# Experts of a decoder layer on routed rows, in 40 tiles of 128, instead of on all tokens

## The diff under test

Each token is copied only to the two experts that it is routed to. The tokens, as pairs of float16 high and low rows, are scattered by 32 indirect DMAs from GpSimd (24 for the first 12 batches, 8 for the last 4) to a table in DRAM, sorted by expert and padded to tiles of 128 rows: 26 tiles for the first 12 batches and 14 for the rest. The positions are counted with matmuls on the 0/1 choices, and the table is cleared by two DMAs in phase 9. Routing of the first 12 batches moves from phase 15 to phase 14. For each tile, the rows are loaded and turned by TensorE (2 matmuls), ScalarE copies them, TensorE makes gate and up (24 matmuls of 128 columns) and down (12 of 128 columns), the results are stored to DRAM, and 32 indirect DMAs of GpSimd gather them back by token; VectorE scales them by the routing weights and adds. Which expert a tile belongs to is known only at run time, so VectorE reads its number and copies that expert's weights (128 x 3072 float16) to one of four fixed buffers for each tile. The weights of all experts are loaded and split by GpSimd during phases 2 to 7, 13 and 14 (high parts too, formerly ScalarE's) and stay in SBUF. The work of all engines for the tiles is unrolled.

```diff
+    EARLY = TB - 1
+    SPLIT = EARLY * BPB
+    BLOCKS = (slice(0, SPLIT), slice(SPLIT, B))
+    SIZES = (SPLIT, B - SPLIT)
+    SLOTS = [(2 * N * n + E * (P - 1)) // P for n in SIZES]
+    FULL = [-(-N * n // P) for n in SIZES]
+    TILES = [(g, i) for g in range(2) for i in range(SLOTS[g])]
+    NT = len(TILES)
+    RESIDENT = E - 2
...
+    def staged(batch):
+
+        if not isinstance(batch[0], int):
+            return num(batch) - 2
+        p = num(batch)
+        return p - 2 if 2 <= p < 2 + RESIDENT else p - (B - 3) + RESIDENT if B - 3 <= p < B - 1 else None
...
+        W_all = sb("W_all", [P, E, 2, 3, HID], F16, whole)
...
+                if isinstance(batch[0], int) and num(batch) == CLEAR_AT:
+                    sp.wait_ge(consts_done, 1)
+                    for g in range(2):
+                        sp.dma_start(rows_dram[g].rearrange("(p k) c -> p k c", p=P), repeat(zero[:, :], P, SLOTS[g]))                          .then_inc(rows_zeroed, 16)
...
+            def load_rows(i):
+
+                g, k = TILES[i]
+                if k == 0:
+                    sp.wait_ge(rows_out[g], 16 * 2 * SIZES[g])
+                if i >= XS:
+                    sp.wait_ge(rows_turned, i - XS + 1)
+                sp.dma_start(xt[i % XS][:, :], rows_dram[g][P * k:P * k + P, :]).then_inc(xt_in[i % XS], 16)
+
+            def store_rows(i):
+
+                g, k = TILES[i]
+                sp.wait_ge(eo_copied, i + 1)
+                sp.dma_start(eo_dram[g][P * k:P * k + P, :], eo[i % HS][:, :]).then_inc(eo_stored[i % HS], 16)
...
+            def scatter(g, b, c):
+
+                n = b - SPLIT * g
+                rows = XB1[:, n, :] if g else XB0[:, n, :]
+                nc.gpsimd.indirect_dma_start(out=rows_dram[g][:, :],
+                                             out_offset=bass.IndirectOffsetOnAxis(ap=slot[:, c, b:b + 1], axis=0),
+                                             in_=rows, in_offset=None).then_inc(rows_out[g], 16)
+
+            def gather(g, b, c):
+
+                nc.gpsimd.indirect_dma_start(out=G[:, b, c, :], out_offset=None, in_=eo_dram[g][:, :],
+                                             in_offset=bass.IndirectOffsetOnAxis(ap=slot[:, c, b:b + 1], axis=0))\
+                  .then_inc(gathered[b // BPB], 16)
+
+            def split_weights(e):
+
+                pool.wait_ge(wst_in, 16 * 3 * (e + 1))
+                for i in range(3):
+                    dst = W_all[:, e] if isinstance(e, int) else W_all[:, bass.ds(e, 1)].rearrange("p o a i h -> p (o a) i h")
+                    nc.gpsimd.tensor_copy(dst[:, 0, i, :], wst[:, i, :])
+                    pool.drain()
+                    nc.gpsimd.tensor_tensor(dst[:, 1, i, :], wst[:, i, :], dst[:, 0, i, :], ALU.subtract).then_inc(w_split, 1)
...
+                if here == B - 2:
+                    for k in range(EARLY):
+                        low_rows(k)
+                    pool.wait_ge(rows_lo, EARLY)
+                    pool.wait_ge(rows_zeroed, 32)
+                    pool.wait_ge(placed, 1)
+                    for b in range(SPLIT // 3):
+                        for c in range(2):
+                            scatter(0, b, c)
...
+                if here == B - 1:
+                    for b in range(SPLIT // 3, SPLIT):
+                        for c in range(2):
+                            scatter(0, b, c)
...
+            routed = [(b, c) for b in range(SPLIT, B) for c in range(2)]
+            back = [(b, c) for b in range(SPLIT) for c in range(2)]
+            for i in range(NT):
+                low_hidden(i)
+                if POOL_AT.get(i) == "Y":
+                    gate_values(last_batch)
+                if POOL_AT.get(i) == "N":
+                    token_moments(2 + 2 * TB, BLOCKS[1])
+                if POOL_AT.get(i) == "B":
+                    low_rows(EARLY)
+                k = i - SCATTER_FROM
+                if k == 0:
+                    pool.wait_ge(rows_lo, TB)
+                    pool.wait_ge(placed, 2)
+                if 0 <= k < len(routed):
+                    scatter(1, *routed[k])
+                k = i - GATHER_FROM
+                if k == 0:
+                    for j in range(HS):
+                        pool.wait_ge(eo_stored[j], 16 * len(range(j, SLOTS[0], HS)))
+                if 0 <= k:
+                    for b, c in back[2 * k:2 * k + 2]:
+                        gather(0, b, c)
+            for b, c in back[2 * (NT - GATHER_FROM):]:
+                gather(0, b, c)
+            for j in range(HS):
+                pool.wait_ge(eo_stored[j], 16 * len(range(j, NT, HS)))
+            for b, c in routed:
+                gather(1, b, c)
+            for k in range(TB):
+                token_moments(3 + 2 * TB + k, block_at(k))
...
+            def split_rows(i):
+
+                act.wait_ge(rows_turned, i + 1)
+                if i >= 3:
+                    act.wait_ge(up_filled, i - 2)
+                nc.scalar.activation(xT[i % 3][:, :], PS[:, 4, 2 * P * (i % 2):2 * P * (i % 2) + 2 * P], ACT.Copy)\
+                  .then_inc(rows_split, 1)
+
+            def silu(i):
+
+                act.wait_ge(gate_filled, i + 1)
+                if i >= 2:
+                    act.wait_ge(h_done, i - 1)
+                nc.scalar.activation(sg[i % 2][:, :], PS[:, 2 * (i % 2), :], ACT.Silu).then_inc(silu_done, 1)
+
+            def high_hidden(i):
+
+                act.wait_ge(h_done, i + 1)
+                if i >= HS:
+                    act.wait_ge(d_done, i - HS + 1)
                 nc.scalar.activation(hhi[i % HS][:, :], hh[i % HS][:, :], ACT.Copy).then_inc(hhi_done, 1)
...
+            def copy_out(i):
+
+                act.wait_ge(d_done, i + 1)
+                if i >= HS:
+                    act.wait_ge(eo_stored[i % HS], 16 * (i // HS))
+                nc.scalar.activation(eo[i % HS][:, :], PS[:, 5, D * (i % HS):D * (i % HS) + D], ACT.Copy).then_inc(eo_copied, 1)
...
+            def copy_weights(i):
+
+                if i == 0:
+                    dve.wait_ge(w_split, 3 * E)
+                    dve.wait_ge(scored, STEPS * (B - 1))
+                    dve.wait_ge(qs_done, B)
+                if i == HS - 1:
+                    dve.wait_ge(pv_done, KT * B)
+                if i >= HS:
+                    dve.wait_ge(d_done, i - HS + 1)
+                e = dve.value_load(expert_of[0:1, i:i + 1], min_val=0, max_val=E - 1)
+                nc.vector.tensor_copy(wcur[i % HS][:, :, :, :].rearrange("p a i h -> p (a i h)"),
+                                      W_all[:, bass.ds(e, 1)].rearrange("p o a i h -> p (o a i h)")).then_inc(w_copied, 1)
+
+            def hidden(i):
+
+                dve.wait_ge(silu_done, i + 1)
+                dve.wait_ge(up_filled, i + 1)
+                if i >= HS:
+                    dve.wait_ge(hlo_done, i - HS + 1)
+                nc.vector.tensor_tensor(hh[i % HS][:, :], sg[i % 2][:, :], PS[:, 2 * (i % 2) + 1, :], ALU.mult)\
                   .then_inc(h_done, 1)
...
+            copy_weights(0)
+            copy_weights(1)
             copy_values(last_batch)
...
+            for i in range(NT):
+                hidden(i)
+                if i + 2 < NT:
+                    copy_weights(i + 2)
...
+            def turn_rows(i):
+
+                pe.wait_ge(xt_in[i % XS], 16 * (i // XS + 1))
                 if i == 0:
                     pe.wait_ge(mx_reduced, UNITS * B)
                 else:
+                    pe.wait_ge(rows_split, i)
+                for part in range(2):
+                    at = 2 * P * (i % 2) + P * part
+                    ins = nc.tensor.matmul(PS[:, 4, at:at + P], xt[i % XS][:, P * part:P * part + P], ident16[:, :],
+                                           start=True, stop=True)
+                ins.then_inc(rows_turned, 1)
+
+            def up(i):
+
+                pe.wait_ge(rows_split, i + 1)
+                pe.wait_ge(w_copied, i + 1)
+                if i >= 2:
+                    pe.wait_ge(h_done, i - 1)
+                w, x = wcur[i % HS], xT[i % 3]
+                for m, filled in enumerate((gate_filled, up_filled)):
+                    for c in range(HC):
+                        hid = slice(P * c, P * c + P)
+                        ins = split_product(PS[:, 2 * (i % 2) + m, hid], w[:, 0, m, hid], w[:, 1, m, hid],
+                                            x[:, 0:P], x[:, P:2 * P], True)
+                    ins.then_inc(filled, 1)
+
+            def down(i):
+
+                pe.wait_ge(hlo_done, i + 1)
+                if i:
+                    pe.wait_ge(eo_copied, i)
+                w, dst = wcur[i % HS], PS[:, 5, D * (i % HS):D * (i % HS) + D]
+                for c in range(HC):
+                    hid = slice(P * c, P * c + P)
+                    nc.tensor.matmul(dst, hhi[i % HS][:, hid], w[:, 0, 2, hid], start=(c == 0), stop=False, skip_group_check=True)
```

(113 more changed lines are left out.)

600 lines of the change are left out of this document (229 added, 371 removed).

## What the kernel has to compute

```python
flat_x = x.reshape(-1, C)                       # 1600 x 128
logits = flat_x @ Wr
top_vals, top_idx = jax.lax.top_k(logits, 2)
rw = jax.nn.softmax(top_vals, axis=-1)
combine = jnp.sum(rw[..., None] * jax.nn.one_hot(top_idx, 8), axis=1)
g = jnp.einsum('nc,ech->neh', flat_x, Wg)
u = jnp.einsum('nc,ech->neh', flat_x, Wu)
h = jax.nn.silu(g) * u
eo = jnp.einsum('neh,ehc->nec', h, Wd) * 12 ** -0.5
out = jnp.einsum('ne,nec->nc', combine, eo)
# then: x = layernorm(x + out)
```

## The kernel as it stood

| | before |
|---|---|
| median of 3 executions | 1010.27 us (1008.44 to 1010.7) |
| the profiled execution | 1006.73 us, span 1005.0 us |
| PE / DVE / ACT / POOL busy | 828.0 / 696.3 / 617.9 / 558.6 us |
| share of the chain that ended last: PE, DVE, issue, POOL | 45%, 18%, 14%, 12% |
| expert matmuls, first and last | about 740 us to about 975 us |

### Profiler output for the unedited kernel

One profiled execution on the slowest core, in us unless ns is written; L12 is line 12 of the kernel. 1 busy time (PEld: TensorE's weight loads), 2 busy tenths in 40 slices (PEclk: granted clock), 3 DMA queues, 4 the chain that ended last, 5 costly groups with the idle time before them and its releaser, 6 DMA issues.

```text
span 1005.0 us, 22287 instructions
## 1 busy us (share of the span) xinstructions
PE 828.0 (82%) x7829; PEld 425.1 (42%) x7829; DVE 696.3 (69%) x1444; ACT 617.9 (61%) x1072; POOL 558.6 (56%) x753
## 2 busy tenths in 40 slices
PE   6656487888898888888988889888877889998892
PEld 3644233444344444434444444444433444444451
DVE  5569757777777887777777787776655655556644
ACT  3221113887787787777778778777775556666661
POOL 5776702656745755565564674622145466666664
PEclk9657566999999999999999999999999999999997
DMA  5000254152352353254245237312010211101001
GB/s 135 30 0 2 70 86 102 32 91 61 59 105 56 65 90 74 62 74 87 57 67 98 54 57 125 73 45 47 1 52 1 90 39 66 64 33 63 33 1 34
DMA packets 30361, 59.86 MB, mean 60 GB/s; under 512 B 4307, under 2 KB 14267, under 8 KB 30275
## 3 DMA queue, kind: packets, MB, share of 16 engines
q1 hardware_dynamic: 30274, 58.66, 27.4%
HBM read 45.13 MB, written 13.52 MB: 58 GB/s over the span
## 4 chain that ended last, share of the span: by engine, by line
PE 45%; DVE 18%; issue 14%; POOL 12%; ACT 3%; DVEq 3%; POOLq 2%; DMA 2%; SPq 1%; ACTq 0%
PE PS L1521 13%; PE PS L1488 11%; DVE mxs L1231 10%; POOL hlo L752 7%; PE PS L1347 4%; PE PS L1504 4%; PE PS L1349 3%; PE PS L1348 3%; PE PS L1360 2%; POOL wlo L744 1%; PE PS L1410 1%; DVE xe L1267 1%; POOL tsm L569 1%; DVEq L1234 1%; PE PS L1481 1%
## 5 line engine op out<-in xcount | busy, mean ns | idle before, releaser
L1231 DVE TENSOR_REDUCE mxs<-PS 128x1 f32<-128x481 f32 (+1 forms) x624 | 381.7, 651 | 123.3 <-PE PS L1488 113.1
L872 ACT ACTIVATE pr<-PS 128x800 f32<-128x800 f32 (+1 forms) x384 | 310.2, 837 | 94.9 <-PE PS L1504 93.2
L1488 PE MATMUL PS<-khi,qbd 64*128 64x481 f16 (+1 forms) x576 | 190.2, 382 | 64.0 <-DVE mxs L1231 60.4
L752 POOL TENSOR_TENSOR hlo<-hh,hhi 128x400 f16<-128x400 f32 x128 | 126.6, 998 | 96.0 <-ACT hhi L934 95.9
L1521 PE MATMUL PS<-pr,vs 128*18 128x200 f32 x3072 | 168.5, 337 | 1.6 <-issue 0.9
L1504 PE MATMUL PS<-qs,ks 57*128 57x200 f16 x1536 | 162.7, 250 | 6.2 <-ACT pr L872 6.2
L1281 DVE TENSOR_TENSOR hh<-sg,PS 128x400 f32<-128x400 f32 x128 | 72.4, 568 | 95.1 <-ACT sg L941 91.5
L662 POOL TENSOR_TENSOR xlo<-exact,xhi 128x512 f16<-128x512 f32 (+1 forms) x48 | 52.7, 1099 | 131.7 <-ACT exact L795 131.7
L1488 PEld LDWEIGHTS PS<-khi,qbd 64*128 64x128 f16 x576 | 52.0, 93 | 165.9 <-DVE mxs L1231 126.9
L671 POOL TENSOR_TENSOR klo<-exact,khi 128x361 f16<-128x361 f32 x64 | 55.8, 874 | 90.7 <-ACT exact L803 90.7
L1521 PEld LDWEIGHTS PS<-pr,vs 128*18 128x18 f32 x3072 | 71.1, 97 | 58.6 <-issue 26.0
(11 more groups left out here) (219 smaller groups left out, 1570.8 us busy)
## 6 DMA issues: line engine op xcount, KB each, us to landing
ks<-k_dram SPq DMA_DIRECT2D x192, 90.2 KB
ct<-in_ctx SPq DMA_DIRECT2D x16, 704.0 KB
k_dram<-khi SPq DMA_DIRECT2D x16, 361.0 KB, 2.9
k_dram<-klo SPq DMA_DIRECT2D x16, 361.0 KB, 3.5
cb<-comb SPq DMA_DIRECT2D x6, 800.0 KB, 4.3
wst<-in_L_ffn_Wg SPq DMA_DIRECT2D x8, 256.0 KB, 2.8
wst<-in_L_ffn_Wu SPq DMA_DIRECT2D x8, 256.0 KB, 3.2
wst<-in_L_ffn_Wd SPq DMA_DIRECT2D x8, 256.0 KB, 4.2
```

The lines of the kernel that those rows point to most:

```text
L752: nc.gpsimd.tensor_tensor(hlo[i % HS][:, :], hh[i % HS][:, :], hhi[i % HS][:, :], ALU.subtract)\
L872: nc.scalar.activation(pr[u % 4][0:w, :, :, :].rearrange("p g h q -> p g (h q)"), score[h][0:w], ACT.Exp, scale=SCALE).then_inc(exp_done, 1)
L1231: nc.vector.reduce_max(mxs[s][:, tile, c:c + 1], mxp[unit_slot(s, unit)][:, 0:CHW[c]], AXL.X)\
L1488: nc.tensor.matmul(dst, rows, khi[s][half, keys], start=True, stop=True).then_inc(mx_filled, 1)
```

## Expected

It took matmul columns to bound the old expert stage and all engines to be near 2 to 4 us a tile after; 740 + 8 (attention) + 132 (tiles) + 44 (end) = 924 us, predicted as 925 us, between 885 and 980 us.

## Measured

Change in run time: -6.2%.

| | before | after |
|---|---|---|
| median | 1009.36 us | 947.11 us (943.54 to 948.56, 4 runs) |
| ratio to before, 95% interval | 1 | 0.9379 (0.9348 to 0.9409) |
| profiled span | 1005.0 us | 945.7 us |
| first hh of the experts starts | 740.7 us | 771.1 us |
| last hh starts | 983.1 us | 898.2 us |

What follows compares the result with a forecast made beforehand.

Steps and rivals of the forecast that it cites:

- Matmul columns bound the stage: Expert stage before: 128 units of 9 x 400 matmul columns, about 192 us plus waits, of about 235 us.
- 3.3 us a tile: Expert stage after: all engines near 2 to 4 us a tile, taken as 3.3 us, 132 us for 40 tiles.
- The bound of 2.0 us for TensorE: Expert tiles: 38 matmuls of 128 columns need 2.0 us at the same column rate, 3.8 us if weight loads no longer hide.
- The copy takes 1.3 us, or 2.7 us at the rate of one element: VectorE's weight copy per tile: 1.3 us if float16 moves in pairs, 2.7 us if not.
- 740 us plus 8: Time before the expert stage: 740 us, plus 8 us in attention for weight splits, scatters and clearing, most fitting on GpSimd.
- The end takes 44 us: End of the kernel: 30 us before, growing to 44 us with eight gathers at 1 us each and 6 us for landing.
- The way to a slower kernel: Rival: one-element copy and gathers make a tile 5.5 us, attention loses 20 us, total 1030 us; chance of slower 0.10.

## Review

### Why the prediction was right, and where it was not

The forecast was 925 us, between 885 and 980 us, and faster. The kernel took 947 us against 1009 us.

**The main cause.** The expert stage has less of everything. Only two of eight experts are computed for a token, so matmul columns fall from 192 to 81 us (at 2.4 GHz) and element columns from 51,200 to 20,480, and the scaling of tokens for each expert goes. From the first to the last hh the stage fell from 242.4 to 127.1 us. When the kernel before was cut to these amounts of matmul and element-wise columns, with all its units and waits kept, it took 908.5 us instead of 1010.2 us, and its stage 147.7 us. That 95 of the stage's 115 us can be had so shows that the amount of work is the cause. The remaining 20 us of the stage were not isolated; fewer, larger steps, the missing scaling of tokens and the weight splits moved to attention are candidates. Of the 115 us that the stage gained, the kernel lost 56 us elsewhere, 30.4 us by a later start of the stage and 25.6 us by a longer end.

**"Matmul columns bound the stage": this step was wrong.** It was read from PE being busy for 44.8 of 50 us. With only the matmul columns cut to 168 of 400, the kernel took 996.3 us, a gain of 13 us. Two things stood in its place. Many steps waited for the scaling of tokens on VectorE (ScalarE idle for 1.90 us before its part of it, and 4.07 us for two units whose columns take 3.0 us); such steps hold 106 us of the 242 us, and 105 us with the columns cut. And TensorE, with waits between fewer columns, was granted a clock of 0.60 to 0.66 in the middle of the stage instead of 1.00 (1.2 GHz most of the time), so steps of 1.52 us, their columns at 2.4 GHz, mostly fell only to 1.26 us, their fewer columns at 1.2 GHz. With the element-wise work alone cut, the kernel took 964.5 us and PE was busy for 50 of 50 us. So the two took turns as the limit, and the error did no harm to the forecast because the change cuts both.

**"3.3 us a tile": right as a mean, but partly by luck.** It was taken from all engines having 2 to 4 us of work a tile. Forty tiles took 127.1 us from the first to the last hh, 3.26 us from one to the next. The bound of 2.0 us for TensorE was right too, since an undisturbed tile takes 2.1 us and the weight load of 0.10 us stays hidden behind 128 columns. The other 1.2 us a tile comes from disturbed tiles, which the forecast did not price one by one: with a scatter 2.9 us, with two gathers about 4.2 us. The most goes to routing the last four batches, which VectorE normalizes, ranks and places between tiles: from 788.3 to 822.1 us seven tiles took 33.8 us, 19 us over the pace of 2.1 us. This is read from the trace, and no run took it out.

**"The copy takes 1.3 us, or 2.7 us at the rate of one element": too high alone, right in the mean.** The copy of 3072 float16 values takes 0.96 us, 3.2 elements a ns. The Trainium skill, "VectorE: DVE Perf Modes", section "The perf-mode tier table (the rule you actually need)", gives a tensor_copy of bf16, which like float16 has 16 bits, within SBUF the 4x rate, 693 ns for 2048 elements; the trace agrees, with 0.96 us for 3072. The mean of 40 copies is 1.39 us, which meets the forecast's 1.3 us by chance: 27 take about 0.96 us, and 13 that run into GpSimd's hlo take 1.77 to 3.16 us. In turn the copy stretches an hlo from 1.16 to as much as 1.96 us, and a scatter from 0.99 to 1.50 us. By the Trainium skill, "GPSIMD Engine Reference", section "8. Key points", VectorE and GpSimd share their SBUF interfaces and contend when VectorE runs in a 2-port mode; the trace shows each of the two engines slowed by the other. Without the copy the kernel took 931.8 us, so it costs 15 us.

**"740 us plus 8": this term was mis-sized, and it is the miss.** The first rows of a tile reached TensorE at 767.1 us, not at 748 us. The forecast had put the 24 scatters into idle time of GpSimd in attention, because that engine was busy for only 59% there. But the scatters stand late in its order of work, and each instruction waits for those ahead. The positions were ready at 714.4 us (VectorE), and GpSimd was idle for 23.5 us until 718.2 us. It was waiting for another result of VectorE, for operations on the queries that stand ahead of the scatters:

```profile
714.21 0.18 DVE L1301 CAST slot<-slot_f 100x24 uint32<-100x24 f32 x1
```

```profile
718.17 0.22 POOL L671 TENSOR_TENSOR qless<-qrows,mrow 128x16 f16<-128x16 f16 x1 [23.49 <-DVE mrow L1329]
...
730.13 1.26 POOL L773 DMA_INDIRECT rows_dram<-XB,slot  x1 [0.34 <-POOL XB L764]
...
762.91 0.99 POOL L773 DMA_INDIRECT rows_dram<-XB,slot  x1 [0.30 <-issue]
```

After the query operations came a weight split and the low halves of the rows, so the scatters could start only at 730.1 us, and at 1.3 us each they lasted until 764 us, 11 us past the end of attention. With plain stores from SyncE in their place the first rows came at 749.9 us, and the kernel took 930.6 us, 16.5 us less.

Attention itself ended later too: its last exp started at 750.9 us, before at 734.8 us. The scatters account for 2.6 us of that. The trace places the rest: matched one by one, the exp instructions run 0.2 us behind those of the kernel before until 678 us, and 22.6 us behind at 720 us, of which 16.1 us are left at the end. There VectorE now normalizes the tokens and ranks the experts a phase earlier, between the column maxima that TensorE waits for. That this is the cause is read from the waits; no run tested it. The timeline of PE in the kernel after shows the two waits (in brackets):

```profile
682.39 0.58 PE L1581 MATMUL PS<-khi,qbd 64*128 64x481 f16 x1 [2.48 <-DVE mxs L1322]
...
703.89 0.58 PE L1581 MATMUL PS<-khi,qbd 64*128 64x481 f16 x1 [5.28 <-DVE mxs L1322]
```

TensorE stood idle for 2.48 us and for 5.28 us, and behind each wait its clock was granted at 0.50 for a while: a matmul of 481 columns took 0.58 us, where it takes 0.37 us at 2.4 GHz. From 700 to 720 us it ran at 1.2 GHz throughout. The kernel before kept 1.00 from 650 to 720 us.

**"The end takes 44 us": the number was near, 47.5 us from the last hh, but by luck.** It was the old end of 30 us, counted from 975 us, plus 14 us for eight gathers at 1 us, by the nearest small GpSimd operation, and their landing. But experts still ran in those 30 us: the last hh started at 983.1 us and the last expert matmul at 986.1 us. From the last hh the old end is 21.9 us, and it grew by 25.6 us, not by 14 us. A gather takes 1.0 us and 0.3 us more before the next, and 12 of them, not eight, stand behind the last hlo (907.3 to 922.7 us). With plain loads in their place the end took 25.6 us, and the kernel 914.6 us.

**The way to a slower kernel did not come.** It needed 5.5 us a tile and 20 us lost in attention; of these the second nearly came, with 16 us. From 150 to 650 us the busy times of TensorE, VectorE and ScalarE are within about 1 us of before in every 50 us, although GpSimd is busy for 4 to 10 us more in six of these ten stretches: the weight splits found room.

### What to carry to other kernels

A busy share of 90% on one engine does not say that cutting its work gives the time back. Ask what the same steps wait for when its work is smaller, and whether it keeps its clock: here the columns alone gave 11 us of stage, the element-wise work alone 41 us, and both 95 us.

Idle time of an engine can be used only by work that is ready when the gap is there and that stands next in its order. Here the 24 scatters (1.3 us each) had their positions at 714.4 us but stood behind work that waited for something else, and started at 730.1 us. So the place of such work is found from when its input is ready and from what stands ahead of it, not from the busy share.

Price an indirect DMA on GpSimd at its issue, 1.3 us each for 100 rows here. Those beside or behind the last matmuls are what a better version would remove first: 16.5 us for the early scatters, 32.5 us for the gathers.

### What was not expected of the hardware

- TensorE lost its full clock while it was working in every step. With nine matmuls of 168 columns in each unit of about 1.8 us, the granted clock was 0.60 to 0.66 for 100 us, with PE recorded busy for 35 to 36 of 50 us and waits of 0.3 to 0.9 us between units.
- A matmul of 128 columns behind a new weight load of 0.10 us started every 0.055 us, as its column count gives.
- VectorE's copy of 3072 float16 values slows GpSimd's indirect DMA, 0.99 to 1.50 us, but is not slowed by it (0.96 to 1.02 us in six cases). With GpSimd's hlo of 512 columns one of the two takes about the sum of both: the copy 2.05 us instead of 0.96 us, or the hlo 1.8 us instead of 1.16 us.
- The same shows in the kernel before: xelo takes 1356 ns in the median and 565 ns at the shortest. At 877.63 us it runs for 1.35 us beside an hlo that starts at 877.62 us.
